# Four graph layers in one kernel: where the attention heads split a tile, and what stands in the joint ahead of them

## The chip, the cores and the metric

The kernel runs on one core of one Trainium2 chip. The core has five engines that work side by side, each through its own list of instructions: TensorE (PE in the rows, its weight loads PEld), VectorE (DVE), ScalarE (ACT), GpSimd (POOL) and SyncE (SP), which here only issues transfers. They meet at semaphores. The metric is the time of one execution on the device in microseconds (us), the median of several runs. The profile is of one further execution, taken by the hardware profiler.

## What is computed

Four layers, each added to its input and normalised row by row, over a graph of N = 1354 nodes with 512 features. The third is the one that matters here, a graph attention with eight heads followed by a small MLP:

```python
Wh = jnp.einsum('nf,hfd->hnd', x, W)
e_src = jnp.einsum('hnd,hd->hn', Wh, a1)
e_dst = jnp.einsum('hnd,hd->hn', Wh, a2)
e = jax.nn.leaky_relu(e_src[:, :, None] + e_dst[:, None, :], ALPHA)
e = jnp.where(adj[None] > 0, e, NEG)
att = jax.nn.softmax(e, axis=-1)
h = jnp.einsum('hnm,hmd->hnd', att, Wh)
...
x = _layernorm(x + _L2_gnn_ref(x, adj, ...), axis=-1)
```

The first two layers are products of the adjacency matrix (the second on its symmetric, degree-scaled form), the fourth is a masked attention over all nodes with query, key and value weights.

## The kernel before

The 1354 nodes are cut into T = 11 tiles of 128 rows, the last of 74. Every engine's list is written out by hand, so its order is the order of the code, and an instruction that waits holds up all that stands behind it on its engine.

The second layer's product `ay` ends in a joint in which x2 (the second layer's output) is turned, projected to `Wh`, and reduced to the two vectors of logits. `ln1` on VectorE norms a tile, keeps x2 plus the bias b4 in `r_x` (L1097), and serves TensorE's turned tiles and logits of the tiles before. On ScalarE the functions `x2T_out`, `row_out` and `wh_out` copy the turned x2, the row of logits of head 0 (`drow`) and the projected rows from PSUM.

Then come eight heads of eleven steps, heads 0 and 1 written out, the other six as three rounds of a loop. Step t of a head is row tile t:

- VectorE (`scores`) makes the scores: a sum of the row of e_dst and the tile's own e_src with the leaky slope (L1205), then mask, negation and minimum in one instruction (L1208). For the three tiles in `SOFT` it makes no sum: there ScalarE rectifies the row (`leaky`, L697), GpSimd's queue adds the other half by an accumulating transfer into the buffer `E` (L511), and VectorE only masks. `AHEAD` says how many steps ahead of its own a soft row is rectified.
- ScalarE (`exps`) takes the exponential (L711), then copies the turned tile before from PSUM (`take_pt`, L681). In step 0 it also scales the head's weights (`wp_hi`, L721).
- TensorE (`heads`) turns the exponentials of tile t by eleven transposes (L1629) and multiplies the turned tile t - 1 with the head's `Wh` in float32 (`weigh`, L1612). Tiles in `SPLIT` go through two float16 parts instead: ScalarE copies the high half (L679), VectorE makes the low one (`turn_lo`, L1173), and the product has three float16 terms (L1605 to L1608).
- VectorE reads the product out in two groups, tiles 0 to 5 (`TA` = 6) in step 9 and tiles 6 to 10 in step 5 of the next head (`take_enc`); a split tile in a group adds three small operations.

Scores of tiles with a sum live in two buffers, soft ones in two others, the exponentials and the turned tiles in two each. SP loads the rows of a head's logits (`load_d`) when the head two before is done, and in the joint the weights of later stages: `w4` for the MLP, `M32` and `w_row` (folded query and key weights) and `wv` and `v_row` for the fourth layer.

## Time and profile before

| | us |
|---|---|
| median of three timed runs | 961.81 |
| lowest and highest of them | 959.81, 964.0 |
| the profiled execution | 961.43 |
| its span, first to last instruction | 959.6 |
| TensorE busy, matmuls | 914.2 |
| weight loads of TensorE | 617.9 |
| VectorE busy | 702.4 |
| ScalarE busy | 445.5 |
| heads, first turn to last | 336.31 to 642.58 |

The heads take about a third of the span. Busy times are shares of an engine, not of a chain: which engine the others wait for is read from the timelines, where each row gives the start and duration of an instruction (or of several equal ones in a row), and in brackets the idle time ahead of it with what ended it.

### The profile page before, as it was taken

The page shows a single profiled execution, that of the slowest core. Times are in us where ns is not written, and L with a number is a line of the kernel's source. Part 1 is how long each engine was busy: PE and PEld are TensorE (multiplying, and loading weights), DVE is VectorE, ACT ScalarE, POOL GpSimd, SP SyncE. Part 2 cuts the span into 40 slices and gives each one's busy share as a digit, 9 for nine tenths or more (in the row PEclk, how much of TensorE's full clock was granted, in tenths as well). Part 3 has the DMA queues.
Part 4 walks back from the last instruction along what each step waited for, and adds up shares of the span by engine and source line. Part 5 has one row for each costly group of instructions (what it writes and reads, how often), then busy time and mean ns, then how long its engine had stood idle before and what let it go on. Part 6 is the DMA issues. An engine that isn't in the chain of part 4 may idle for free.

```text
span 959.6 us, 16169 instructions
## 1 busy us (share of the span) xinstructions
PE 914.2 (95%) x6129; PEld 617.9 (64%) x6129; DVE 702.4 (73%) x1399; ACT 445.5 (46%) x445; POOL 40.2 (4%) x52
## 2 busy tenths in 40 slices
PE   5999999999999889999999999998998999999994
PEld 2444454444455589999999999994545665565541
DVE  5798975217556678999899988967696576776774
ACT  3672450110111278988988988975422212112110
POOL 0010000000000000000100100000000000000000
PEclk9999989999999879999999999999999999999996
DMA  9879020014220263434434333211000011121110
GB/s 356 346 165 344 32 86 2 0 34 156 67 78 29 70 183 96 81 103 103 88 87 102 82 100 63 58 29 58 0 1 1 31 41 42 40 80 40 43 50 17
DMA packets 23228, 81.14 MB, mean 85 GB/s; under 512 B 2611, under 2 KB 4019, under 8 KB 23182
## 3 DMA queue, kind: packets, MB, share of 16 engines
q1 hardware_dynamic: 19150, 61.00, 18.0%
q0 software_dynamic: 4032, 19.52, 10.4%
q8 instruction: 30, 0.49, 0.2%
q14 instruction: 16, 0.13, 0.0%
HBM read 57.08 MB, written 3.91 MB: 64 GB/s over the span
## 4 chain that ended last, share of the span: by engine, by line
PE 76%; DVE 10%; issue 5%; ACT 4%; DMA 3%; SPq 1%; ACTq 0%; POOL 0%; DVEq 0%
PE ps L1512 21%; PE ps L1460 17%; PE ps L1612 15%; PE ps L1629 9%; PE ps L1450 3%; DMA r_s<-in_adjT_dram 3%; PE ps L1659 2%; PE ps L1441 2%; PE ps L1432 1%; PE ps L1760 1%; DVE r_st L1173 1%; ACT r_st L679 1%; DVE bns L956 1%; PE ps L1682 1%; PE ps L1477 1%
## 5 line engine op out<-in xcount | busy, mean ns | idle before, releaser
L1612 PE MATMUL ps<-r_s,r_st 128*128 (+2 forms) x1760 | 200.5, 270 | 0.0
L1612 PEld LDWEIGHTS ps<-r_s,r_st 128*128 128x128 f32 (+1 forms) x1760 | 197.4, 189 | 0.9
L1208 DVE CUSTOM_DVE_ANT_0 r_at<-r_at,r_s 128x1354 f32<-128x1354 f32 x88 | 137.8, 1566 | 6.0 <-issue 3.1
L681 ACT ACTIVATE r_st<-ps 128x1408 f32<-128x1408 f32 x80 | 107.2, 1340 | 40.3 <-PE ps L1629 40.1
L1205 DVE SCALAR_TENSOR_TENSOR r_at<-r_at,es_pair 128x1354 f32<-128x1354 f32 x64 | 104.1, 1626 | 7.5 <-ACT r_at L711 3.4
L1512 PE MATMUL ps<-r_y,r_s 128*128 (+3 forms) x924 | 107.1, 277 | 0.8 <-DVE r_s L1326 0.8
L1512 PEld LDWEIGHTS ps<-r_y,r_s 128*128 128x128 f16 x924 | 69.0, 98 | 38.1 <-DVE r_s L1326 1.0
L1512 PE MATMUL ps<-r_at 128*128 128x512 f16 x363 | 82.7, 387 | 3.1 <-DVE r_at L1356 3.1
L1460 PE MATMUL ps<-r_xs,r_s 128*128 128x512 f16 x363 | 80.2, 385 | 0.0
L1460 PE MATMUL ps<-r_y,r_at 128*128 128x512 f16 x363 | 80.0, 379 | 0.0
L821 ACT ACTIVATE r_s<-r_s,nmax,k 128x1354 f32<-128x1354 f32 x11 | 16.7, 1516 | 119.3 <-DVE nmax L1351 119.3
L1512 PEld LDWEIGHTS ps<-r_at 128*128 128x128 f16 x363 | 35.7, 99 | 45.7 <-issue 3.4
L1629 PE MATMUL ps<-ident,r_s 128*128 128x128 f32 x484 | 61.7, 277 | 3.1 <-ACT r_s L711 3.1
L1460 PEld LDWEIGHTS ps<-r_xs,r_s 128*128 (+1 forms) x363 | 36.1, 100 | 43.9 <-issue 2.2
L711 ACT ACTIVATE r_s<-r_at,nmax 128x1354 f32<-128x1354 f32 x44 | 62.5, 1421 | 0.3 <-DVE nmax L1208 0.3
L711 ACT ACTIVATE r_at<-r_at,nmax 128x1354 f32<-128x1354 f32 x44 | 62.6, 1422 | 0.0
L1460 PEld LDWEIGHTS ps<-r_y,r_at 128*128 (+1 forms) x363 | 35.5, 98 | 41.5
L1629 PE MATMUL ps<-ident,r_at 128*128 128x128 f32 x484 | 61.4, 276 | 0.0
L1629 PEld LDWEIGHTS ps<-ident,r_s 128*128 128x128 f32 x484 | 55.2, 147 | 3.4 <-ACT r_s L711 3.4
L1629 PEld LDWEIGHTS ps<-ident,r_at 128*128 128x128 f32 x484 | 55.3, 147 | 0.2
L1036 DVE SCALAR_TENSOR_TENSOR r_y<-ps,ycol,r_y 128x512 f16<-128x512 f32 x11 | 8.3, 751 | 49.3 <-ACT r_y L623 49.3
L637 ACT ACTIVATE r_xs<-ps 128x512 f16<-128x512 f32 x11 | 6.6, 598 | 74.3 <-PE ps L1537 74.3
(268 smaller groups left out, 1197.3 us busy)
## 6 DMA issues: line engine op xcount, KB each, us to landing
r_at<-r_at POOLq DMA_DIRECT2D x24, 677.0 KB, 5.3
r_st<-in_adj_dram SPq DMA_DIRECT2D x22, 677.0 KB, 4.0
r_at<-e_dst_rows SPq DMA_DIRECT2D x7, 1354.0 KB, 6.1
r_s<-in_adjT_dram SPq DMA_DIRECT2D x3, 2112.0 KB, 21.8
r_st<-in_adj_dram SPq DMA_DIRECT2D x6, 704.0 KB, 9.4
r_xs<-in_adj_dram SPq DMA_DIRECT2D x5, 704.0 KB, 10.7
r_y<-in_xT_dram SPq DMA_DIRECT2D x4, 704.0 KB, 11.7
out_dram<-r_x SPq DMA_DIRECT2D x10, 256.0 KB
```

What stands on the lines that cost most here:

```text
L681: nc.scalar.activation(PT[:, s % 2, :], src, ACT.Copy).then_inc(pt_ready, 1)
L711: nc.scalar.activation(PR[s % 2][:, 0:N], src, ACT.Exp, scale=-1.0, bias=top).then_inc(p_ready, 1)
L821: nc.scalar.activation(S3[:, b, 0:N], S3[:, b, 0:N], ACT.Exp, scale=kc(KAPPA), bias=nmax[:, b:b + 1], accum_out=rs3[:, b:b + 1]).then_inc( ...
L1205: ch(v.scalar_tensor_tensor(out=dst, in0=drow[:, hh, 0, :], scalar=es_pair[:, s:s + 1], in1=drow[:, hh, 1, :], op0=ALU.add, op1=ALU.max))
L1208: v.tensor_tensor_reduce(out=dst, in0=dst, in1=mask[:, t, :], scale=-1.0, scalar=BIG, op0=ALU.add, op1=ALU.min, accum_out=top).then_inc(g_ ...
L1441: last = mm(ps[:, AQ_BANK[t], :], r_at[:, part, j, bass.ts(t, P)], q[:, j, :], start=(j == 0 and part == 0), stop=(j == T - 1 and part == 1))
L1450: last = mm(ps[:, AQ_BANK[t], :], r_at[:, part, j, bass.ts(t, P)], q[:, j, :], start=(j == 0 and part == 0), stop=(j == T - 1 and part == 1))
L1460: last = mm(out_bank, left(a, j), right[:, bb, j, :], start=(j == 0 and part == 0), stop=(j == T - 1 and part == 2))
L1512: last = mm(out, left(a, k), right(bb, k), start=(k == ks[0] and n == 0), stop=(k == ks[-1] and n == 2))
L1612: last = mm(ps[0:w, bank, c0:c0 + HW], PT[:, s % 2, j * P:j * P + w], Wh[:, j, bass.ts(h, 1), :].rearrange("p h d -> p (h d)"), start=(j = ...
L1629: last = tr(ps[:, 3 * (s % 2) + j // KD, bass.ts(j % KD, P)], PR[s % 2][:, bass.ts(j, P)], ident[:])
L1659: last = mm(ps[:, 2 + m, 0:w], w1[:, k, bass.ts(m, P)], encT[:, k, i:i + w], start=(k == 0), stop=(k == KD - 1))
```

## The change

Tile 6 is split instead of tile 1, the soft tiles are 5, 8 and 10 instead of 4, 7 and 9, and a soft row is rectified five steps ahead instead of four. In the joint, ScalarE copies the last turned x2 ahead of the row copies; the first soft row of head 0 is rectified ahead of the last but one copy of projected rows. In every head ScalarE scales the weights in step 1 and VectorE makes their low part in step 3. VectorE's sum of x2 and b4 for the last tile moves from the joint to head 0's last step, and a fill of a PSUM bank from step 1 to step 3. On SP the loads of `M32`, `w_row`, `wv`, `v_row` and `w4` wait for the ninth step of heads 1 and 2.

```diff
-SPLIT = (1,)
-SOFT = (4, 7, 9)
-AHEAD = 4
+SPLIT = (6,)
+SOFT = (5, 8, 10)
+AHEAD = 5
...
-            sp.wait_ge(x2T_ps, T)
-            sp.wait_ge(x2_kept, T)
-            sp.dma_start(w4, w4T.rearrange("(k p) d -> p k d", p=P)).then_inc(ld_mlp, 16)
...
-            sp.wait_ge(wh_ps, T)
+            sp.wait_ge(d_used, 1)
+            load_d(2, 0)
+            sp.wait_ge(g_ready, T + 9)
             sp.dma_start(M32, folded[0:D, :].rearrange("(k p) d -> p k d", p=P)).then_inc(ld_fold, 16)
             sp.dma_start(w_row, folded[D:D + 1, :][0].partition_broadcast(P)).then_inc(ld_fold, 16)
+            sp.wait_ge(d_used, 2)
+            load_d(3, 1)
+            sp.wait_ge(g_ready, 2 * T + 9)
             sp.dma_start(wv, wvT.rearrange("(k p) d -> p k d", p=P)).then_inc(ld_qkv, 16)
             sp.dma_start(v_row, bv[0].partition_broadcast(P)).then_inc(ld_bv, 16)
-            with sp.Fori(1, H // 2) as hp:
+            sp.wait_ge(x2_kept, T)
+            sp.dma_start(w4, w4T.rearrange("(k p) d -> p k d", p=P)).then_inc(ld_mlp, 16)
+            with sp.Fori(2, H // 2) as hp:
...
+            x2T_out(T - 1, 0)
             row_out(0)
-            x2T_out(T - 1, 0)
             row_out(1)
             row_out(2)
-            wh_out(T - 2, 1)
...
+            act.wait_ge(dve_g, 1)
+            leaky(0, SOFT[0])
+            wh_out(T - 2, 1)
...
-                    if t == 0:
+                    if t == 1:
                         h = 2 * hp + hh
...
-                    if t + AHEAD in SOFT:
+                    if t + AHEAD in SOFT and not (first and s == 0):
                         leaky(hp, s + AHEAD)
...
-                v.tensor_tensor(r_x[:, t, :], x2[:, b, :], brow[:], ALU.add).then_inc(x2_kept, 1)
+                if before_end(t, 1):
+                    keep_x2(t, b)
...
+                    if first and s == 3:
                         dve.wait_ge(ed_ps, T)
                         v.memset(ps[64:P, 7, :], 1.0).then_inc(pad_ready, 1)
+                    if first and s == T - 1:
+                        dve.wait_ge(x2_ready, T)
+                        keep_x2(T - 1, 0)
...
+                    if t - 2 in SPLIT:
+                        turn_lo(hp, s - 2)
                     if t == T - 1:
...
-                    if t == 2:
+                    if t == 3:
                         dve.wait_ge(wp_hi, h + 1)
...
-                    if t - 2 in SPLIT:
-                        turn_lo(hp, s - 2)
...
-                    if t == 5 and not (first and hh == 0):
+                    if t == 4 and not (first and hh == 0):
                         dve.wait_ge(o_done, h * T)
```

Line numbers of the changed kernel are higher, by three to six on ScalarE and by ten to sixteen in VectorE's heads.

ScalarE at the joint before, from the last copy of projected rows that stands ahead of the logits' rows to head 0's third exponential (L657 copies the rows of logits, L637 the turned x2, L642 projected rows, L711 is an exponential, L721 scales weights, L697 rectifies, L681 copies a turned tile):

```order
L642 ACTIVATE r_s<-ps,back 128x8x64
L657 ACTIVATE r_at<-ps 128x512 x2
L637 ACTIVATE r_xs<-ps 128x512
L657 ACTIVATE r_at<-ps 128x512 x2
L657 ACTIVATE r_at<-ps 128x330 x2
L642 ACTIVATE r_s<-ps,back 128x8x64
L711 ACTIVATE r_at<-r_at,nmax 128x1354
L642 ACTIVATE r_s<-ps,back 128x8x64
L721 ACTIVATE r_s<-r_s,wh_sc 128x11x64
L697 ACTIVATE r_at<-r_at,es_pair 128x1354
L711 ACTIVATE r_s<-r_at,nmax 128x1354
L681 ACTIVATE r_st<-ps 128x1408
```

The same place of ScalarE's list now, where L640 is the turned x2, L660 the rows of logits, L645 projected rows, L699 the rectified row, L717 an exponential, L683 a copied tile and L727 the scaled weights:

```order
L645 ACTIVATE r_s<-ps,back 128x8x64
L640 ACTIVATE r_xs<-ps 128x512
L660 ACTIVATE r_at<-ps 128x512 x4
L660 ACTIVATE r_at<-ps 128x330 x2
L699 ACTIVATE r_at<-r_at,es_pair 128x1354
L645 ACTIVATE r_s<-ps,back 128x8x64
L717 ACTIVATE r_at<-r_at,nmax 128x1354
L645 ACTIVATE r_s<-ps,back 128x8x64
L717 ACTIVATE r_s<-r_at,nmax 128x1354
L683 ACTIVATE r_st<-ps 128x1408
L727 ACTIVATE r_s<-r_s,wh_sc 128x11x64
L717 ACTIVATE r_at<-r_at,nmax 128x1354
```

The rectified row and the scaled weights no longer stand between the first and the second exponential: one moved ahead of the first, the other behind the copy of tile 0.

VectorE around the low half of the split tile in a head of the loop before (L1205 sum, L1208 mask and minimum, L1173 low half, the rows that only set registers among them):

```order
L1205 SCALAR_TENSOR_TENSOR r_at<-r_at,es_pair 128x1354
L61 REGISTER_ALU
L1207 MEMSET junk 128x1
L1208 ISA r_at,nmax<-r_at,r_s 128x1354
L1208 ISA nmax 128x1
L1173 SCALAR_TENSOR_TENSOR r_st<-ps,r_st 128x1408
L1198 REGISTER_ALU
L1199 ISA
L1207 MEMSET junk 128x1
L1208 ISA r_at,nmax<-r_at,r_s 128x1354
```

VectorE around the same operation now (L1219 sum, L1222 mask and minimum, L1183 low half):

```order
L1222 ISA nmax 128x1
L1212 REGISTER_ALU
L1221 MEMSET junk 128x1
L1222 ISA r_at,nmax<-r_at,r_s 128x1354
L1222 ISA nmax 128x1
L1181 REGISTER_ALU
L1183 SCALAR_TENSOR_TENSOR r_st<-ps,r_st 128x1408
L1219 SCALAR_TENSOR_TENSOR r_at<-r_at,es_pair 128x1354
L61 REGISTER_ALU
L1221 MEMSET junk 128x1
L1222 ISA r_at,nmax<-r_at,r_s 128x1354
```

Before, the low half stood behind a step with a sum and ahead of one without; now it stands behind a step without a sum and ahead of tile 9, which has one.

SP's list behind the mask tiles before (e_dst_rows are the rows of a head's logits in DRAM, L446 loads a head's):

```order
L438 DMA r_xs<-in_w4T_dram 128x2x512
L441 DMA e_dst_rows<-r_s 8x1408
L442 DMA e_dst_rows<-r_s 8x1408
L446 DMA r_at<-e_dst_rows 128x2x1354
L454 DMA r_xs<-folded_weights 128x4x512
L455 DMA r_xs<-folded_weights 128x512
L456 DMA r_at<-in_wvT_dram 128x4x512
L457 DMA r_at<-in_bv_dram 128x512
```

SP's list there now, L442 being a head's rows:

```order
L437 DMA e_dst_rows<-r_s 8x1408
L438 DMA e_dst_rows<-r_s 8x1408
L442 DMA r_at<-e_dst_rows 128x2x1354 x2
L452 DMA r_xs<-folded_weights 128x4x512
L453 DMA r_xs<-folded_weights 128x512
L442 DMA r_at<-e_dst_rows 128x2x1354
L457 DMA r_at<-in_wvT_dram 128x4x512
L458 DMA r_at<-in_bv_dram 128x512
L460 DMA r_xs<-in_w4T_dram 128x2x512
```

The five weight transfers moved behind the rows of head 2 and head 3, and `w4` to their end.

## Rows read from the trace of the kernel before

**Rows 1.** The page: busy us, share of the span, instructions of each engine.

```profile
PE 914.2 (95%) x6129; PEld 617.9 (64%) x6129; DVE 702.4 (73%) x1399; ACT 445.5 (46%) x445; POOL 40.2 (4%) x52
```

**Rows 2.** Heads 1 to 7: length, busy PE, PEld, DVE, ACT, POOL, clock, DMA share, GB/s.

```profile
380.03:642.58 262.55, 260.19 (x2510) 257.87 (x2510) 232.75 (x345) 231.24 (x181) 18.07 (x21) 1.00 0.36 83
```

**Rows 3.** Chain that ended last, in time: start, us, what; a turn, a product.

```profile
400.13 1.21 PE ps L1629 x11
401.34 2.40 PE ps L1612 x22
```

**Rows 4.** Timeline of TensorE: start, us, instruction; head 1's first turn, then head 4.

```profile
380.03 1.37 PE L1629 MATMUL ps<-ident,r_s 128*128 128x128 f32 x11
...
494.07 1.37 PE L1629 MATMUL ps<-ident,r_at 128*128 128x128 f32 x11
...
496.75 1.42 PE L1629 MATMUL ps<-ident,r_s 128*128 128x128 f32 x11
...
500.58 1.37 PE L1629 MATMUL ps<-ident,r_at 128*128 128x128 f32 x11
502.28 0.22 PE L1606 MATMUL ps<-r_s,r_st 128*128 128x130 f16 x1 [0.32 <-DVE r_st L1173]
...
503.26 1.37 PE L1629 MATMUL ps<-ident,r_s 128*128 128x128 f32 x11
```

**Rows 5.** Timelines of ScalarE, VectorE, TensorE in head 4: copies behind two turns.

```profile
499.14 1.33 ACT L679 ACTIVATE r_st<-ps 128x1408 f16<-128x1408 f32 x1
500.51 1.62 DVE L1173 SCALAR_TENSOR_TENSOR r_st<-ps,r_st 128x1408 f16<-128x1408 f32 x1 [0.53 <-ACT r_st L679]
...
514.09 1.37 PE L1629 MATMUL ps<-ident,r_at 128*128 128x128 f32 x11
...
515.49 1.34 ACT L681 ACTIVATE r_st<-ps 128x1408 f32<-128x1408 f32 x1 [0.58 <-PE ps L1629]
```

**Rows 6.** Timeline of VectorE in head 4: a sum and its mask.

```profile
503.55 1.63 DVE L1205 SCALAR_TENSOR_TENSOR r_at<-r_at,es_pair 128x1354 f32<-128x1354 f32 x1
505.22 1.57 DVE L1208 CUSTOM_DVE_ANT_0 r_at<-r_at,r_s 128x1354 f32<-128x1354 f32 x1
```

**Rows 7.** Timelines of ScalarE, VectorE, TensorE at the start of head 0.

```profile
336.51 0.69 ACT L642 ACTIVATE r_s<-ps,back 128x512 f32<-128x512 f32 x1 [0.59 <-PE ps L1512]
337.24 0.90 ACT L721 ACTIVATE r_s<-r_s,wh_sc 128x704 f16<-128x704 f32 x1
338.04 1.41 ACT L697 ACTIVATE r_at<-r_at,es_pair 128x1354 f32<-128x1354 f32 x1
339.35 1.41 ACT L711 ACTIVATE r_s<-r_at,nmax 128x1354 f32<-128x1354 f32 x1
...
337.23 0.08 DVE L1208 DVE_READ_ACCUMULATOR2_ANT nmax<- 128x1 f32 x1
...
340.81 2.61 PE L1629 MATMUL ps<-ident,r_s 128*128 128x128 f32 x11 [3.13 <-ACT r_s L711]
...
351.14 1.38 PE L1629 MATMUL ps<-ident,r_s 128*128 128x128 f32 x11
```

**Rows 8.** Stretches (columns as in rows 2) and a row of TensorE's timeline.

```profile
340.00:350.00 10.00, 9.19 (x44) 9.19 (x45) 6.08 (x8) 5.96 (x5) 0.79 (x1) 0.50 0.98 271
...
733.00:760.00 27.00, 26.15 (x238) 17.20 (x237) 12.14 (x18) 5.99 (x9) 2.31 (x2) 1.00 0.08 27
...
732.54 2.75 PE L1512 MATMUL ps<-r_s,r_y 128*128 128x512 f16 x12 [1.98 <-DVE r_at L1310]
```

**Rows 9.** Timelines of VectorE and TensorE in the joint.

```profile
322.19 0.69 DVE L1097 TENSOR_TENSOR r_x<-r_xs,brow 128x512 f32<-128x512 f32 x1
...
324.36 0.45 PE L1512 MATMUL ps<-wa_parts,r_xs 128*128 128x16 f16 x12 [1.41 <-DVE r_s L1125]
```

**Rows 10.** VectorE's waits (us in total, times, longest), and landings of line L511.

```profile
DVE junk L1207 <- DMA r_at<-r_at: 10.9, 6, 4.6
...
DMA to landing us min/median/max: 5.3/5.3/11.2
```

More of the change, by code:

```diff
@@ L709, in exps @@
                     if first and s == 1:
-                        act.wait_ge(pad_ready, 8)
+                        act.wait_ge(pad_ready, 7)
                     nc.scalar.activation(PR[s % 2][:, 0:N], src, ACT.Exp, scale=-1.0, bias=top).then_inc(p_ready, 1)
@@ L1104, in ln1, with keep_x2 @@
                     take_ed(t - 3, 1 - b)
+            def keep_x2(t, b):
+                v.tensor_tensor(r_x[:, t, :], x2[:, b, :], brow[:], ALU.add).then_inc(x2_kept, 1)
             def x2T_low(t, b):
@@ L1229, in scores @@
                 if first:
-                    ch(v.nop())
+                    for _ in range(1 + 2 * sum(u >= TA for u in SPLIT)):
+                        ch(v.nop())
                 assert ch.n == KG
```

## The prediction

> **What bounds the kernel now.** I read the page first. TensorE is busy for 95% of the span [rows 1], so time can go only where TensorE stands still, waits, or runs at its lower clock. The change touches the eight heads of the third stage and the joint before them, so I then took the heads apart in three views: the chain of waits, the timeline of TensorE, and the timelines of ScalarE and VectorE at the places where TensorE's rows stop following each other. I count heads 0 to 7 and tiles 0 to 10, as the code does; tile 6 is the seventh.
>
> In a head TensorE alternates: it turns tile t (L1629), then multiplies tile t-1 (L1612). The chain shows 1.21 us for a turn and 2.40 for a product, 3.61 together [rows 3]. Tile 10 is narrow, and the distance from tile 0's turn to tile 1's is 2.68 (494.07 to 496.75) [rows 4]. The split tile's product, in float16, takes 0.98 (502.28 to 503.26) [rows 4]. A head without any wait is therefore 2.68 + 9 x 3.61 + (1.21 + 0.98) = 37.36 us. Two waits stand in rows 4. From tile 1's turn to tile 2's there are 3.83 us instead of 3.61, and from tile 2's turn (500.58) to tile 3's (503.26) there are 2.68 instead of 2.19, because the split product starts at 502.28 although the turn ahead of it was over at 501.79. Rows 5 name who is late: VectorE's low half of the split tile (L1173) starts at 500.51, when ScalarE's high half (L679, from 499.14) has ended. ScalarE could have copied 1.40 us after the turn began, as it does in tile 6 of the same head (turn at 514.09, copy at 515.49, after 0.58 us of idling) [rows 5], which would be 498.15. At a head's start it is behind, because the scaled weights (L721) and a rectified row (L697) stand in its queue there.
>
> In head 0 the loss is larger. The second turn starts at 340.81 after 3.13 us of idling, released by the exponential that starts at 339.35 [rows 7]. And from 340 to 350 the granted clock is 0.50, the level of 1.2 GHz [rows 8].
>
> **The change part by part.** The sum is made against the profiled execution's own 961.43 us, of which 959.6 are the span; the median of the three timed runs is 961.81, so the two stand 0.4 apart and I carry no correction.
>
> *Split tile moved from 1 to 6.* Heads 1 to 7 run from 380.03 [rows 4] to the last turn at 642.58, 262.55 us [rows 2]. Without waits that stretch is 7 x 37.36 less the 3.61 after the last turn, 257.91. At stake: 4.64 us. Does the new place wait? Let tile 6's turn start at 0. ScalarE's copy starts at 1.40 and takes 1.33, VectorE's half takes 1.62 [rows 5], and TensorE begins 0.15 after it (500.51 + 1.62 to 502.28): 4.52 in all with the 0.04 between the two. TensorE itself arrives after the turn, tile 5's product and tile 7's turn, at 1.21 + 2.40 + 1.21 = 4.82. That leaves 0.30 to spare. VectorE must be free at 2.77. It is busy 232.75 of the 262.55 us [rows 2], a steady head neither gains nor loses an operation on it, and (262.55 - 232.75) / 7 leaves 4.3 us a head; so it runs ahead and waits there, all the more as step 8, where it does so, needs no sum. Behind the wait stand the sum and mask of tile 9 and all that VectorE does later: the low half is done at 4.39, mask 9 is ready 1.67 + 1.57 later [rows 6] at 7.63, the exponential (1.41 [rows 7]) and the hand-overs on both sides of it (0.04 and 0.05) bring tile 9's turn to 9.13. TensorE is due there at 3.61 + 2.19 + 3.61 = 9.41. It is the tightest place, 0.28 to spare. I take the whole 4.64, with 0 as the other end.
>
> Weight loads (PEld) fill 257.87 of the 262.55 us and matmuls 260.19 [rows 2]; the Trainium skill, page "Trainium Kernel Development and Optimization", section Performance Expectations, holds matmul busy time for a bad measure and the weight loads' share for a good one. By the matmuls 2.36 us could be won here, by the weight loads 4.68, and this trace's own spacing of turns agrees with the second.
>
> *Rectified rows five steps ahead, soft tiles 5, 8, 10.* The same three steps (0, 3, 5) issue the rectified rows, so ScalarE does no more work; each row's transfer on the gpsimd queue has one more step, 3.61 us, to land. A landing takes 5.3 us, and 11.2 at worst [rows 10]. VectorE's waits for it, 10.9 us in all with 4.6 as the longest, in head 0 [rows 10], cost TensorE nothing in heads 1 to 7, where its stops are those above. Cost and gain 0. In head 0, however, that 4.6 would be next in line once TensorE is faster, and there it is taken away too: the row of tile 5 is rectified ahead of the exponentials, and no weights load beside its transfer.
>
> *ScalarE at the joint.* Between the last copy of projected rows (336.51) and the second exponential (339.35) stand the scaled weights (337.24) and a rectified row (338.04) [rows 7]. The first moves to step 1 behind the copy, the second ahead of the first exponential into idle time. The second exponential can then start at 337.24 by ScalarE's queue; by VectorE, whose mask was ready at 337.31 and now comes no later, at 337.35. Gain 339.35 - 337.3 = 2.05; the ends are 0, if another wait stands right behind, and 2.11. TensorE's idle time there shrinks from 3.13 to about 1.1.
>
> *The clock behind that gap.* From 340.81 to 351.14 [rows 7] TensorE ran two turns, one product and the split product in 10.33 us; at 2.4 GHz they take 1.21 + 2.40 + 1.21 + 0.98 = 5.80. Gain 4.53 if the clock stays at 1.00, 0 if it falls all the same. The nearest row for an idle time of about 1 us is at 732.54: there TensorE had idled 1.98, and the clock after it is 1.00 [rows 8]. I take 4.53.
>
> *VectorE at the joint.* The sum of x2 and the bias (L1097, 0.69) leaves the way from the last norm to TensorE's next logits, which waited 1.41 us for VectorE [rows 9], and ScalarE's copy of the last turned tile now precedes the row copies, so that it isn't late either. Between 0 and 0.69; I take 0.3. The addition comes back once in head 0's last step, where VectorE has the 4.3 us of a head as cover; without the cover it costs 0.69 once.
>
> *Loads.* The transfers of the folded weights, value weights and w4 move out of the joint on SP's queue, behind waits for the ninth mask of heads 1 and 2. Behind them in that queue stand the row loads of heads 3 and 4, wanted a head or more later; the weights themselves are wanted after the heads, over 180 us later. Cost 0. Beside a rectified row's transfer they could at worst make it land in 11.2 instead of 5.3 us, as in the joint now; less the added step of 3.61 that is 2.3 us in each of two heads, under the 4.3 that VectorE has to spare. The read-out of tiles 6 to 10 grows by the split tile's three small operations, once on the way behind head 7; between 0 and 0.7, and I take 0 since the MLP's first product covers it.
>
> Sum: 4.64 + 2.05 + 4.53 + 0.3 = 11.5. 961.4 - 11.5 = 949.9.
>
> **Rivals.** *The clock falls again.* The remaining gap of 1.1 us, with the sparse work of the joint before it, may be enough. For it: the joint's gaps did lower it before [rows 8]. Against it: 732.54 [rows 8]. Price: the 4.53 are not won, 954.4. The Trainium skill's page "TensorE: Matmul & The Clock Gate", section A second HAM failure mode, reports micro-idles between groups of matmuls that make the clock swing, which would be this case; the heads' own rows don't show it: with a wait of half a microsecond in each, their clock is 1.00 throughout [rows 2].
>
> *The split still waits.* If ScalarE is late by more than 0.3 at tile 6, or tile 9's turn is late, the wait only moves. Price at the size of now: 954.5. Against it stands the 0.58 us by which ScalarE idles in tile 6 [rows 5].
>
> *VectorE becomes the bound.* It stands still at step 8 for ScalarE's half, and each sum behind it is late. Up to 0.28 that is free; from there it costs in each of eight heads. To end slower than before by 0.5% (966.6) it takes 16.7 / 8 = 2.1 us more, a chain of 11.5 instead of 9.13. Each duration in it would have to be a quarter longer, so it is unlikely.
>
> *The joint stays as it was.* If the second exponential still waits, for a mask or the projected rows, the gap and the clock's fall stay: 4.64 + 0.3 won, 956.5.
>
> **How the numbers follow.** Forecast 0.70 (949.9), clock alone 0.15 (954.4), split alone 0.08 (954.5), both 0.02 (959.0), joint unchanged 0.03 (956.5), VectorE 0.02 (967). The range reaches up to 954.6 and so takes in the clock and the split; downwards it takes 0.4 more from the joint and 1.6 for the spread of the runs before (959.81 against 961.43): 947.9. About 0.5%, 4.8 us, is what a measurement can tell from no change: faster 0.95, same 0.03, slower 0.02.
>
> **What would show it.** In the changed profile the turns of each head should be 2.7, then 3.6 throughout, with one 2.2 from tile 7 to tile 8, 37.4 in all; VectorE should idle 2 to 4 us ahead of its low half, and TensorE not at all. The second turn of head 0 should start about 1 us after the first has ended, with a granted clock of 1.00 up to tile 3. A clock of 0.50 there, a distance of over 3.7 to tile 9's turn, or heads of 38 us make the forecast wrong, each by the term named.

## The result and the profile after

| | before | after |
|---|---|---|
| median, us (six runs each) | 961.24 | 952.43 |
| lowest to highest | 959.81 to 964.0 | 951.24 to 953.97 |
| ratio, 95% interval | | 0.991 (0.9893 to 0.9926) |
| profiled execution; its span | 961.43; 959.6 | 953.97; 952.2 |

The change wins 8.8 us. The forecast was 949.9, a gain of 11.5, in a range of 947.9 to 954.6. The time lies in the range, 2.5 us above the forecast. The heads alone fall that much short; the other stretches miss by less, one of them upwards, and nearly cancel (second profile below). That profile is of a later execution of the same kernel (952.34 us, span 950.5) and shows what belongs to one execution only.

The span falls into four stretches, cut at the start of head 0's first turn, of head 1's first turn and of head 7's last turn:

| stretch, us | before | after | after, second profile | change forecast |
|---|---|---|---|---|
| up to head 0 | 336.31 | 335.07 | 335.08 | -0.3 |
| head 0 | 43.71 | 37.91 | 37.81 | -6.6 |
| heads 1 to 7, to the last turn | 262.55 | 260.43 | 260.43 | -4.6 |
| behind the last turn | 317.02 | 318.75 | 317.22 | 0 |

First the line of the page that answers to [rows 1] (busy us, share of the span, instructions), then that of the stretch of heads 1 to 7, with the columns of [rows 2].

```profile
PE 908.9 (95%) x6129; PEld 613.8 (64%) x6129; DVE 701.1 (74%) x1399; ACT 445.5 (47%) x445; POOL 40.3 (4%) x52
```

```profile
372.99:633.42 260.43, 258.99 (x2511) 258.00 (x2510) 233.48 (x347) 231.07 (x181) 18.07 (x21) 1.00 0.40 95
```

TensorE's weight loads are the same as before (258.00 for 257.87). The stretch itself is 2.12 us shorter and still 2.43 longer than its weight loads. So some wait is left. The timeline of TensorE in the changed kernel, columns as in [rows 4] (turns are now L1644, products L1627, the split one L1621), shows where:

```profile
335.07 1.39 PE L1644 MATMUL ps<-ident,r_at 128*128 128x128 f32 x11 [0.60 <-ACT r_at L717]
338.20 1.42 PE L1644 MATMUL ps<-ident,r_s 128*128 128x128 f32 x11 [1.74 <-ACT r_s L717]
...
341.93 1.37 PE L1644 MATMUL ps<-ident,r_at 128*128 128x128 f32 x11
...
485.97 1.37 PE L1644 MATMUL ps<-ident,r_at 128*128 128x128 f32 x11
...
489.26 1.42 PE L1644 MATMUL ps<-ident,r_s 128*128 128x128 f32 x11 [0.47 <-ACT r_s L717]
...
511.14 1.37 PE L1644 MATMUL ps<-ident,r_s 128*128 128x128 f32 x11
512.35 0.22 PE L1621 MATMUL ps<-r_s,r_st 128*128 128x130 f16 x1
...
513.31 1.37 PE L1644 MATMUL ps<-ident,r_at 128*128 128x128 f32 x11
...
723.58 4.07 PE L1527 MATMUL ps<-r_s,r_y 128*128 128x512 f16 x12 [1.98 <-DVE r_at L1325]
```

At the split tile TensorE waits no longer: from 511.14 to 513.31 there are 2.17 us, as the forecast had it (2.2). But in head 4 the second turn comes 3.29 us after the first, where [rows 4] had 2.68, and ScalarE's exponential is named. Heads 1, 3, 5 and 7 run as forecast; heads 2, 4 and 6, each the first of a round of the loop, do not:

| us from the first turn of a head to that of the next | head 1 | 2 | 3 | 4 | 5 | 6 |
|---|---|---|---|---|---|---|
| before | 37.99 | 38.06 | 37.99 | 38.07 | 37.98 | 38.09 |
| after | 37.39 | 38.22 | 37.37 | 38.18 | 37.36 | 38.16 |

ScalarE's and VectorE's timelines of the changed kernel around the start of head 4, and VectorE's at its split tile (L717 exponential, L683 copy, L699 rectified row; L1222 mask, L1219 sum, L1190 copy of the two heads' scores, L1183 low half):

```profile
483.92 1.43 ACT L717 ACTIVATE r_at<-r_at,nmax 128x1354 f32<-128x1354 f32 x1 [1.67 <-DVE nmax L1222]
485.25 1.33 ACT L683 ACTIVATE r_st<-ps 128x1408 f32<-128x1408 f32 x1
486.48 1.41 ACT L699 ACTIVATE r_at<-r_at,es_pair 128x1354 f32<-128x1354 f32 x1
487.79 1.41 ACT L717 ACTIVATE r_s<-r_at,nmax 128x1354 f32<-128x1354 f32 x1
...
480.16 0.18 DVE L1190 COPY es_pair<-es 128x22 f32 x1 [0.47 <-issue]
480.56 1.63 DVE L1219 SCALAR_TENSOR_TENSOR r_at<-r_at,es_pair 128x1354 f32<-128x1354 f32 x1 [0.23 <-DVE es_pair L1190]
...
483.73 0.08 DVE L1222 DVE_READ_ACCUMULATOR2_ANT nmax<- 128x1 f32 x1
...
510.32 1.62 DVE L1183 SCALAR_TENSOR_TENSOR r_st<-ps,r_st 128x1408 f16<-128x1408 f32 x1 [1.85 <-ACT r_st L681]
```

The same mask of the kernel before, in VectorE's timeline, where head 4's first turn began at 494.07 [rows 4], and VectorE's longest pause in that head:

```profile
489.28 0.08 DVE L1208 DVE_READ_ACCUMULATOR2_ANT nmax<- 128x1 f32 x1
...
516.64 1.57 DVE L1208 CUSTOM_DVE_ANT_0 r_at<-r_at,r_s 128x1354 f32<-128x1354 f32 x1 [1.01 <-issue]
```

Before, VectorE had the first mask of head 4 ready 4.7 us ahead of the turn (494.07 - 489.36); after, 2.2 us (485.97 - 483.81). Its pauses in head 4 were short, 0.53 us ahead of the low half in step 3 [rows 5] and 1.01 us later; now there is one long pause, 1.85 us in step 8, three tiles ahead of the next head. At the start of a round come some 0.9 us more (from 479.69 to 480.56), which the kernel before spent as well, but with the larger lead. With that little lead, the chain on ScalarE (exponential, copy, row, exponential) comes to the light: 483.92 to 489.20 for a turn that TensorE could have begun at 488.6.

The remaining gap in head 0 is 1.74 us for the 1.1 forecast. Its rows answer to [rows 7], ScalarE, then VectorE:

```profile
336.72 1.43 ACT L717 ACTIVATE r_s<-r_at,nmax 128x1354 f32<-128x1354 f32 x1 [1.22 <-issue]
...
336.55 0.08 DVE L1222 DVE_READ_ACCUMULATOR2_ANT nmax<- 128x1 f32 x1
```

The second exponential now begins as soon as its mask is there, 0.6 us earlier than forecast. The first turn came 0.9 earlier than forecast too, so the gap between them is wider. Stretches of the changed kernel that answer to [rows 8], and two waits that answer to [rows 10] (us in total, times, longest; then landings of the rectified rows, L514):

```profile
340.00:350.00 10.00, 10.00 (x93) 10.00 (x93) 9.87 (x14) 9.16 (x8) 0.86 (x1) 1.00 0.23 46
...
720.00:730.00 10.00, 8.02 (x34) 3.99 (x33) 5.27 (x14) 2.46 (x4) 0.00 (x0) 0.83 0.01 2
```

```profile
DVE r_st L1183 <- ACT r_st L681: 14.8, 8, 2.1
...
DMA to landing us min/median/max: 5.3/5.3/10.3
```

The clock is 1.00 behind head 0's gap. In the heads VectorE waits for no landing of a rectified row any more; its long wait is the one for ScalarE's high half, eight times. Between 720 and 730 the clock was 0.83 on average, behind the same wait of 1.98 us that left it at 1.00 before [rows 8]; it is taken up below.

### The profile page after: what moved, and what is told of

It reads as the page before. It is cut to its first block, busy times and chain, and to the rows that moved or that the text cites. A ratio compares the mean times of both kernels' runs of the same rounds, so it can differ in the third digit from the quotient of the medians.

```text
span 952.2 us, 16151 instructions
## 1 busy us (share of the span) xinstructions
PE 908.9 (95%) x6129; PEld 613.8 (64%) x6129; DVE 701.1 (74%) x1399; ACT 445.5 (47%) x445; POOL 40.3 (4%) x52
## 4 chain that ended last, share of the span: by engine, by line
PE 42%; DVE 9%; issue 4%; ACT 3%; DVEq 0%; ACTq 0%
PE ps L1527 18%; PE ps L1627 12%; PE ps L1644 7%; PE ps L1775 1%; PE ps L1674 1%; DVE bns L962 1%; PE ps L1697 1%; DVE r_y L1319 1%; DVE r_x L967 1%; ACT r_st L683 1%; DVE rv L859 1%; DVE r_at L1371 1%; DVE pre L1312 1%; DVE amax L1273 0%; ACT r_s L717 0%
## 5 line engine op out<-in xcount | busy, mean ns | idle before, releaser
L1627 PE MATMUL ps<-r_s,r_st 128*128 (+2 forms) x1760 | 198.2, 269 | 0.0
L1627 PEld LDWEIGHTS ps<-r_s,r_st 128*128 128x128 f32 (+1 forms) x1760 | 195.1, 187 | 0.5
L1222 DVE CUSTOM_DVE_ANT_0 r_at<-r_at,r_s 128x1354 f32<-128x1354 f32 x88 | 137.8, 1566 | 3.1
L683 ACT ACTIVATE r_st<-ps 128x1408 f32<-128x1408 f32 x80 | 106.5, 1331 | 8.1 <-PE ps L1644 8.1
L1219 DVE SCALAR_TENSOR_TENSOR r_at<-r_at,es_pair 128x1354 f32<-128x1354 f32 x64 | 103.9, 1623 | 1.9 <-ACT r_at L660 0.9
L717 ACT ACTIVATE r_at<-r_at,nmax 128x1354 f32<-128x1354 f32 x44 | 62.5, 1422 | 12.6 <-DVE nmax L1222 12.4
L717 ACT ACTIVATE r_s<-r_at,nmax 128x1354 f32<-128x1354 f32 x44 | 62.5, 1422 | 11.3 <-DVE nmax L1222 10.1
L1644 PE MATMUL ps<-ident,r_s 128*128 128x128 f32 x484 | 60.5, 273 | 3.2 <-ACT r_s L717 3.2
L1644 PE MATMUL ps<-ident,r_at 128*128 128x128 f32 x484 | 60.3, 273 | 0.6 <-ACT r_at L717 0.6
L1644 PEld LDWEIGHTS ps<-ident,r_s 128*128 128x128 f32 x484 | 54.1, 145 | 3.8 <-ACT r_s L717 3.8
L1644 PEld LDWEIGHTS ps<-ident,r_at 128*128 128x128 f32 x484 | 54.1, 145 | 1.1 <-issue 1.1
L640 ACT ACTIVATE r_xs<-ps 128x512 f16<-128x512 f32 x11 | 6.6, 597 | 75.1 <-PE ps L1552 75.1
## 6 DMA issues: line engine op xcount, KB each, us to landing
r_xs<-in_adj_dram SPq DMA_DIRECT2D x5, 704.0 KB, 11.5
```

Of the source, the lines that this page charges most:

```text
L683: nc.scalar.activation(PT[:, s % 2, :], src, ACT.Copy).then_inc(pt_ready, 1)
L717: nc.scalar.activation(PR[s % 2][:, 0:N], src, ACT.Exp, scale=-1.0, bias=top).then_inc(p_ready, 1)
L1219: ch(v.scalar_tensor_tensor(out=dst, in0=drow[:, hh, 0, :], scalar=es_pair[:, s:s + 1], in1=drow[:, hh, 1, :], op0=ALU.add, op1=ALU.max))
L1222: v.tensor_tensor_reduce(out=dst, in0=dst, in1=mask[:, t, :], scale=-1.0, scalar=BIG, op0=ALU.add, op1=ALU.min, accum_out=top).then_inc(g_ ...
L1627: last = mm(ps[0:w, bank, c0:c0 + HW], PT[:, s % 2, j * P:j * P + w], Wh[:, j, bass.ts(h, 1), :].rearrange("p h d -> p (h d)"), start=(j = ...
L1644: last = tr(ps[:, 3 * (s % 2) + j // KD, bass.ts(j % KD, P)], PR[s % 2][:, bass.ts(j, P)], ident[:])
```

## The experiments

All ratios are against the kernel before, run beside it on the same chip.

**The joint alone.** The kernel before, with the changed order of ScalarE and VectorE in the joint and the moved loads.

```diff
+            act.wait_ge(dve_g, 1)
+            leaky(0, SOFT[0])
+            wh_out(T - 2, 1)
...
-                    if t == 0:
+                    if s == 1 if first and hh == 0 else t == 0:
```

> The kernel before with the joint's edits alone: ScalarE's order, the first rectified row ahead, the two small VectorE operations moved, the loads in heads 1 and 2. Tile 1 stays split, tiles 4, 7 and 9 soft, rows four steps ahead. Theory of the prediction's sum: the joint's terms stand by themselves, 0.3 + 2.05 + 4.53 = 6.9 us, so about 954.3, heads 1 to 7 at 38.0 us each as before. Rival: in head 0 tile 1's low half, which VectorE makes after mask 3, now binds TensorE: in the changed kernel's trace mask 3 is ready at 343.4, the weights' half and the low half bring it to about 346, against 343.1 when TensorE could multiply tile 1; then some 3 us of the 6.9 are lost again and the time is about 957.

Measured: 957.29 us, ratio 0.9967 (0.9954 to 0.998). TensorE's timeline (L1643 turn, L1620 split product):

```profile
338.29 1.42 PE L1643 MATMUL ps<-ident,r_s 128*128 128x128 f32 x11 [1.68 <-ACT r_s L717]
...
346.58 0.22 PE L1620 MATMUL ps<-r_s,r_st 128*128 128x130 f16 x1 [3.19 <-DVE r_st L1183]
```

Head 0 takes 41.20 us. The gap shrinks as in the changed kernel and the clock holds, but tile 1's split product then waits 3.19 us for VectorE. The rival's time, 957, came out. So head 0's gain in the changed kernel needs both parts: the joint's order, and a split tile that is no longer tile 1.

**The heads alone.** The changed kernel, with joint and loads as before.

```diff
-                    if t == 1:
+                    if s == 0 if first and hh == 0 else t == 1:
...
-                    if t + AHEAD in SOFT and not (first and s == 0):
+                    if t + AHEAD in SOFT:
```

> The changed kernel with the joint and the loads of the kernel before: split tile 6, soft tiles 5, 8, 10, rows five steps ahead, but scaled weights and the first row between head 0's first two exponentials and the weights' transfers beside them. Theory: the heads' part is worth what the two traces differ by from head 1's first turn to head 7's last, 262.55 - 260.43 = 2.1 us, so about 959; in head 0 the idle time of 3.1 us ahead of the second turn and a granted clock of 0.50 behind it, as before. Rival (the prediction's term): 4.6 us, about 956.6. Rival: without the joint's edits nothing, 961.

Measured: 957.43, ratio 0.9956 (0.9939 to 0.9973). Heads 1 to 7, and the second turn of head 0:

```profile
380.50:640.85 260.35, 258.91 (x2510) 257.96 (x2510) 232.88 (x345) 230.49 (x181) 18.03 (x21) 1.00 0.37 83
```

```profile
341.31 0.90 PE L1633 MATMUL ps<-ident,r_s 128*128 128x128 f32 x3 [3.14 <-ACT r_s L711]
```

In the heads 2.2 us are won (260.35 against 262.55), the smaller of the two forecasts, and head 0 is at 43.69 as before. The median moved by 3.2; the interval reaches from 2.6 to 5.9 us, so the median alone would not have told the two apart.

**The gap filled.** The kernel before, with 24 needless turns of the identity into an unused bank behind head 0's first turn, so that TensorE works through the gap.

```diff
+                    if first and s == 0:
+                        for _ in range(24):
+                            tr(ps[:, 6, 0:P], ident[:], ident[:])
```

> The kernel before with 24 more transposes of the identity into a PSUM bank that nothing uses there, between TensorE's first and second turn of head 0: about 2.6 us of work that fills the idle 3.13 us, so the second turn starts where it did. If the idle time is what lowers the clock, the granted clock behind it is 1.00 and the turns and products up to tile 3 are 3.5 to 4.5 us earlier; by the prediction's price alone that gives 956.7. Rival: the row of tile 4 lands at about 351 whatever TensorE does, so tile 4 can't be turned before about 354.4, where it was 354.76; then the clock is 1.00 and the time still within 0.5 us of before. Rival: the clock falls all the same, no change.

Measured: 961.26, ratio 1.0011 (0.9994 to 1.0028). TensorE's timeline (L1629 turn, L1606 split product) and VectorE's:

```profile
340.56 1.42 PE L1629 MATMUL ps<-ident,r_s 128*128 128x128 f32 x11 [0.40 <-ACT r_s L711]
...
347.08 0.22 PE L1606 MATMUL ps<-r_s,r_st 128*128 128x130 f16 x1 [1.41 <-DVE r_st L1173]
...
352.96 1.42 PE L1629 MATMUL ps<-ident,r_at 128*128 128x128 f32 x11 [1.13 <-ACT r_at L711]
...
349.83 0.06 DVE L1207 MEMSET junk<- 128x1 f32 x1 [2.90 <-DMA r_at<-r_at]
```

```profile
340.00:350.00 10.00, 8.19 (x87) 7.77 (x85) 7.06 (x10) 8.24 (x7) 0.84 (x2) 1.00 0.94 269
```

The clock stays at 1.00, and in this profile head 0 is 1.5 us shorter, but the median doesn't move: the low half of tile 1 and the row of tile 4, which lands late beside the loads, are next. The clock's 4.5 us are not to be had by the clock alone.

**The gap filled, and the loads moved.** As above, with SP's list as in the changed kernel.

```diff
+                        for _ in range(24):
...
-            sp.wait_ge(wh_ps, T)
+            sp.wait_ge(d_used, 1)
+            load_d(2, 0)
+            sp.wait_ge(g_ready, T + 9)
```

> As e3, with the weights' transfers moved into heads 1 and 2 as in the changed kernel, so that nothing lands beside the row of tile 4. If clock and row each hide the other, this one gains what e3 does not: clock 1.00, the row landed some 5.3 us after its issue at 339.7, TensorE's fourth turn at about 347.6 instead of 351.14 (it still waits for tile 1's low half, ready at 346.5), 3.5 us in all, about 957.7. Rival: the loads cost nothing and this equals e3.

Measured: 957.88, ratio 0.9972 (0.996 to 0.9983). Head 0 takes 40.79, 2.9 less than in the kernel before, and the median is 2.8 lower. Against the filled gap alone that is 1.4 us in the profiled heads and 3.4 in the medians. The loads, at which the forecast put nothing, are worth about that much, 1.4 to 3.4 us, where the old rows land beside them.

**The row out of the round's start.** The changed kernel, ScalarE's heads written out, each next head's first soft row rectified in step 10.

```diff
-                    if t + AHEAD in SOFT and not (first and s == 0):
+                    if t in (3, 5):
                         leaky(hp, s + AHEAD)
+                    if t == T - 1 and n + 1 < H * T:
+                        leaky(hp, s + 1 + SOFT[0])
```

> The changed kernel with ScalarE's eight heads written out one behind the other, and the first soft row of each next head rectified in step 10 of the head before it instead of between the first two exponentials of the new head. Theory: the 0.83 us that heads 2, 4 and 6 of the changed kernel lose in their first three turns (38.2 us against 37.4 of heads 1, 3, 5, 7) is the chain exponential, copy, row, exponential on ScalarE, and the row is the piece of it (1.31 us from its start to the next exponential) that can be had out of the way: heads 1 to 7 then take 37.4 us each, 2.3 to 2.5 us less in all, and the time is 952.4 - 2.4 = 950.0. Rival: what is late there is the mask that VectorE delivers for the new head's first exponential, so that the row only filled a wait: heads 2, 4 and 6 stay at 38.2 and the time is 952.4 within 0.7.

Measured: 949.24, ratio 0.9885 (0.9866 to 0.9904). Heads 1 to 7, and ScalarE's timeline at head 4's start:

```profile
373.11:631.00 257.89, 257.89 (x2510) 257.65 (x2510) 233.46 (x347) 231.86 (x181) 17.18 (x20) 1.00 0.40 96
```

```profile
481.38 1.42 ACT L699 ACTIVATE r_at<-r_at,es 128x1354 f32<-128x1354 f32 x1
483.07 1.43 ACT L717 ACTIVATE r_at<-r_at,nmax 128x1354 f32<-128x1354 f32 x1 [0.27 <-DVE nmax L1224]
484.40 1.32 ACT L683 ACTIVATE r_st<-ps 128x1408 f32<-128x1408 f32 x1
486.22 1.43 ACT L717 ACTIVATE r_s<-r_at,nmax 128x1354 f32<-128x1354 f32 x1 [0.50 <-DVE nmax L1224]
```

The row now fills the time in which ScalarE waited for the mask, and heads 2, 4 and 6 take 37.4 us. That ScalarE's list is also written out was not tried by itself, but the next run keeps ScalarE's loop and comes to the same time.

**VectorE's copy away.** The changed kernel, VectorE's heads written out, the scores of e_src read where they lie. ScalarE's order stays.

```diff
-                ch(v.tensor_copy(es_pair[:], es[:, bass.ts(hp, 2), :].rearrange("p h t -> p (h t)")))
+                if first:
+                    ch(v.tensor_copy(es_pair[:], es[:, 0:2, :].rearrange("p h t -> p (h t)")))
...
-                        ch(v.scalar_tensor_tensor(out=dst, in0=drow[:, hh, 0, :], scalar=es_pair[:, s:s + 1],
+                        ch(v.scalar_tensor_tensor(out=dst, in0=drow[:, hh, 0, :], scalar=es[:, h, t:t + 1],
```

> The changed kernel with VectorE's eight heads written out one behind the other and without its copy of the two heads' scores at the start of a loop round (0.47 us before it issues, the copy, and 0.23 us behind it before the sum of the new head's first row): the sum and ScalarE's bias read the scores where they lie. ScalarE's order stays, with its row between the first two exponentials. Theory: VectorE's 1.0 us at the start of a round is what makes the first mask of heads 2, 4 and 6 late, and everything behind it on ScalarE: without it these heads take 37.4 to 37.5 us in place of 38.2, and the time is 952.4 - 2.3 = 950.1. Rival: the row on ScalarE is the cause alone; then VectorE's earlier mask changes nothing and the time is 952.4 within 0.7.

Measured: 949.18, ratio 0.9883 (0.9864 to 0.9903). Heads 1 to 7, and VectorE's timeline at head 4's start (the end of head 3, then the first sum):

```profile
372.95:630.92 257.97, 257.97 (x2511) 257.69 (x2510) 232.21 (x344) 231.23 (x181) 18.07 (x21) 1.00 0.41 96
```

```profile
478.57 0.06 DVE L1230 MEMSET junk<- 128x1 f32 x1
478.62 1.63 DVE L1220 SCALAR_TENSOR_TENSOR r_at<-r_at,es 128x1354 f32<-128x1354 f32 x1
```

This gives the same time as the run before, with the row still in ScalarE's step 0. The rival "the row alone" falls: the two engines' pieces stand in one chain, and shortening either is enough. On VectorE two things went at once, the copy and the loop, and their shares were not separated: ahead of the copy stood 0.47 us of issue time at head 4 and 0.45 at head 6. The Trainium skill's page "Runtime: NRT & Kernel Launch", section Instruction fetch mechanics, says that a taken branch to a target outside the pages already fetched stalls the engine, and names this as one reason to write loops out. Those 0.47 us would fit it, but no run here shows that they are such a stall; with the row moved, the loop on VectorE was still there and cost TensorE nothing.

**Both mends.** The two edits together, by their last lines:

```diff
+                    if t == T - 1 and n + 1 < H * T:
+                        leaky(hp, s + 1 + SOFT[0])
...
-            with dve.Fori(1, H // 2) as hp:
+            for hp in range(1, H // 2):
                 scores(hp)
```

> The changed kernel with both mends: VectorE without its copy of the two heads' scores, ScalarE's first row of each head in step 10 of the head before. Theory: each of the two alone already took the wait at the start of heads 2, 4 and 6 away (949.24 and 949.18), both pieces stood in one chain, so that the second adds nothing: 949.2 within 0.5. Rival: each left some of the wait, and together they give 0.5 to 1 us more: 948.4.

Measured: 948.81, ratio 0.9855 (0.984 to 0.987), runs from 948.21 to 950.73; the changed kernel beside it had 952.76, from 951.62 to 954.22.

```profile
373.20:630.85 257.65, 257.65 (x2511) 257.57 (x2510) 232.23 (x344) 232.06 (x181) 17.22 (x20) 1.00 0.40 96
```

Little more comes of it: 0.4 us of the median, 0.24 and 0.32 us of the heads, and the ratios' intervals overlap. This is the fastest version: 4 us ahead of the changed kernel. The heads are now as long as their weight loads are busy, 257.65 against 257.57, and at the forecast's floor, worked out from the spacing of turns (257.91). The Trainium skill, page "Trainium Kernel Development and Optimization", section Performance Expectations, names the busy share of weight loads as a good measure of how close a kernel is to its limit, and this stretch agrees.

**The gap put back.** The changed kernel, with ScalarE's old order at head 0's start.

```diff
-            act.wait_ge(dve_g, 1)
-            leaky(0, SOFT[0])
...
-                    if t == 1:
+                    if s == 0 if first and hh == 0 else t == 1:
```

> The changed kernel with the scaled weights and the first rectified row put back between the first two exponentials of head 0 (ScalarE's order there as before the change). Theory: TensorE then waits 3.0 to 3.2 us for the second turn of head 0 in place of 1.74, the clock falls to 0.50 behind that gap and stays there for some 10 us, as in the kernel before, and head 0 takes 43.7 us in place of 37.9: 952.4 + 5.8 = 958.2. Rival: the clock fell in the kernel before because it had already been at 0.50 from 326.3 to 333.1 us, in the joint ahead; with the joint's shorter wait of the changed kernel the clock holds at 1.00 through the 3 us, and only the gap itself comes back: 952.4 + 1.3 = 953.7.

Measured: 955.08, ratio 0.9941 (0.9925 to 0.9957). The second turn, and the stretch behind it:

```profile
339.09 1.42 PE L1642 MATMUL ps<-ident,r_s 128*128 128x128 f32 x11 [3.04 <-ACT r_s L715]
```

```profile
340.00:350.00 10.00, 10.00 (x63) 9.95 (x62) 9.87 (x13) 6.73 (x6) 0.00 (x0) 0.66 0.32 62
```

The gap is 3.04 us and the clock falls behind it. It stays low for less long than in the kernel before (0.66 on average over these 10 us, there 0.50), and head 0 takes 42.50, 4.6 more than with the gap at 1.74; the gap itself is 1.3 of it. The 3.3 left are the stretch from the second turn to head 1 (38.06 for 34.79). The median lies 2.7 above the changed kernel's, between the two expectations. The theory is borne out in kind, not in size.

**The loads put back.** The changed kernel, with four loads in the joint again.

```diff
+            sp.wait_ge(wh_ps, T)
             sp.dma_start(M32, folded[0:D, :].rearrange("(k p) d -> p k d", p=P)).then_inc(ld_fold, 16)
...
+            sp.wait_ge(d_used, 1)
+            load_d(2, 0)
```

> The changed kernel with four of its five moved weight loads (the mask table, the row of weights, the value weights and their row) issued again in the joint, ahead of the drive rows of head 0; the fifth (w4) stays in the heads. Theory: the rows that the loads then hold up, tiles 4 and 5 of head 0, land about 1 us ahead of their use, as rows are rectified five steps ahead and head 0 runs without the low clock: no more than 0.6 us of it is seen, 952.4 to 953.0. Rival: the row of tile 4 landed only at some 351 us in the kernel before, where the changed kernel wants it at 348; then head 0 waits 2 to 3 us at its fifth turn and the time is 954.4 to 955.4. A run of the kernel before with the gap filled, in which the fifth turn waited 1.13 us for such a row, speaks for the rival.

Measured: 951.48, ratio 0.9907 (0.9889 to 0.9925). Within the error the same as the changed kernel. VectorE's longest wait in 330 to 380, and the stretch ahead of 340:

```profile
DVE r_st L1182 <- ACT r_st L680: 3.5, 1, 3.5
```

```profile
330.00:340.00 10.00, 7.67 (x42) 5.67 (x41) 9.77 (x15) 7.62 (x9) 1.05 (x1) 0.83 0.85 216
```

There is no wait for a landing: with rows five steps ahead the loads do no harm in the joint. So their move was of use beside the old rows (the filled gap shows it) and is not needed beside the new ones. In this profile the clock did fall in the gap of 1.73 us, for 3.4 us.

**Rows four steps ahead.** The changed kernel, one constant.

```diff
-AHEAD = 5
+AHEAD = 4
...
-                    if t + AHEAD in SOFT and not (first and s == 0):
+                    if t + AHEAD in SOFT and not (first and s == 1):
```

> The changed kernel with its rectified rows four steps ahead again, as before the change, and nothing else undone: the rows of tiles 5, 8 and 10 are issued in steps 1, 4 and 6 in place of 0, 3 and 5. Theory from the prediction (the step earlier is worth nothing, as VectorE's waits for a landing never reach TensorE) together with what the written-out heads showed (a row in step 0 makes heads 2, 4 and 6 wait 0.83): the row leaves step 0, these heads take 37.4 to 37.6 us, head 0 is as it was, and the time is 949 to 950, better than the changed kernel. Rival: the rows then land one turn later, VectorE waits for them again (10.9 us in the kernel before), and the chain of low half, sum, mask and exponential behind tile 6, with 0.28 us to spare, is late in each head: 7 x 0.5 to 7 x 1 us more, 955 to 959.

Measured: 957.47, ratio 0.9951 (0.9938 to 0.9965), 4.7 us over the changed kernel beside it. ScalarE's and TensorE's timelines at head 4's start (L727 scaled weights), and VectorE's wait:

```profile
491.49 0.89 ACT L727 ACTIVATE r_s<-r_s,wh_sc 128x704 f16 x1
492.28 1.41 ACT L699 ACTIVATE r_at<-r_at,es_pair 128x1354 f32<-128x1354 f32 x1
493.59 1.41 ACT L717 ACTIVATE r_at<-r_at,nmax 128x1354 f32<-128x1354 f32 x1
...
495.05 1.42 PE L1644 MATMUL ps<-ident,r_at 128*128 128x128 f32 x11 [0.64 <-ACT r_at L717]
```

```profile
DVE junk L1221 <- DMA r_at<-r_at: 4.9, 6, 2.2
```

The theory falls. Heads 1 to 7 take 263.69 us, 3.3 more than in the changed kernel, and head 0 39.03, 1.1 more. The second turn of heads 2, 4 and 6 hardly waits any more, but the third one waits longer in all of heads 1 to 7 (4.63 us behind the second in head 4, for 3.83): the row now stands in step 1, behind the scaled weights and ahead of the third exponential. The waits for landings come back as well, the longest, 2.2 us, in head 0. The rows behind that one, VectorE's low half and TensorE's split product:

```profile
359.64 1.63 DVE L1183 SCALAR_TENSOR_TENSOR r_st<-ps,r_st 128x1408 f16<-128x1408 f32 x1 [1.21 <-ACT r_st L681]
...
361.41 0.22 PE L1621 MATMUL ps<-r_s,r_st 128*128 128x130 f16 x1 [0.67 <-DVE r_st L1183]
```

Even there VectorE then stands another 1.21 us for ScalarE's high half, so it is not the landing that makes TensorE late. The rival's time came out, but what shows in TensorE's rows is the row's place in ScalarE's list, not the landings.

**The split put back.** The changed kernel, one constant.

```diff
-SPLIT = (6,)
+SPLIT = (1,)
```

> The changed kernel with the split tile back at 1 and nothing else undone (rows five steps ahead, joint and loads stay as changed). Theory: the split's place alone carries the gain inside the heads, so that tile 2's turn to tile 3's takes 2.7 again in place of 2.17 and heads 1, 3, 5, 7 lose 0.5 to 0.7 us, heads 2, 4, 6 nothing or little as their first turns wait anyway; head 0 waits some 2 us for VectorE's low half of tile 1, as in the run with the joint alone: 952.4 + 0.6 x 4 + 0 to 1 + 1.9 = 956.7 to 957.7. Rival: the low half waits behind the scaled weights and the row that now stand in steps 0 and 1, and each head loses 1 us or more: 961 and above.

Measured: 963.08, ratio 1.0017 (1.0005 to 1.0028). TensorE's timeline in head 4, then VectorE's (L1183 low half, L1232 its part of the weights):

```profile
503.08 0.23 PE L1621 MATMUL ps<-r_s,r_st 128*128 128x130 f16 x1 [1.33 <-DVE r_s L1232]
...
500.54 1.62 DVE L1183 SCALAR_TENSOR_TENSOR r_st<-ps,r_st 128x1408 f16<-128x1408 f32 x1 [1.30 <-ACT r_st L681]
502.08 0.94 DVE L1232 SCALAR_TENSOR_TENSOR r_s<-r_s,wh_sc 128x704 f16<-128x704 f16 x1
```

The rival is right in size; the edit is not a price of the split's place alone. The split product in float16 needs the two-part weights, VectorE's part of which now comes in step 3, behind the low half; with the split at 1 it is 1.3 us late in every head, which takes 38.9 us. The second turns of heads 2, 4 and 6 wait no longer there (2.67 us behind the first), but each head is also longer than in the changed kernel.

**The changed kernel again.** No edit.

> The changed kernel as it is, beside the three others on one chip, for the direct comparison: 952.4 within 0.5. In its profile the clock is expected to fall at the same gaps in some executions and not in others: if the fall behind the 1.98 us wait at 723.58 us is due to the change, it stands in this profile too, and if it is due to the moment, it may be gone, with the stretch behind head 7 then 317.0 us in place of 318.8.

Measured: 952.76, ratio 0.9901 (0.9886 to 0.9916). Behind head 7 the second profile takes 317.22 us and its clock holds where the first one's fell:

```profile
720.00:730.00 10.00, 8.02 (x54) 4.52 (x52) 5.68 (x14) 3.03 (x5) 0.00 (x0) 1.00 0.01 2
```

So the 1.5 us behind head 7 belong to one execution, not to the change. A smaller piece does stay: 317.22 against 317.02, for the read-out that the split tile makes longer.

## Why the prediction was right, and where it was not

The time came out in the range, and the clock's term in head 0 carried about half of the gain, as argued. But the heads won less than half of what was forecast, and the range held only because it reached up to rivals that did not take place; that part is luck. By the prediction's own signs, heads of 38 us were to speak against the split's term, and three of the seven are 38.2. VectorE's idle time ahead of the low half is 1.7 to 2.1 us, at and below the lower end of the 2 to 4 it named.

**Split tile moved: mis-sized.** Forecast 4.64, measured 2.12 (262.55 to 260.43 in both profiles). The new place itself doesn't wait, as worked out: 2.17 from turn to turn, and tile 9's turn in time in spite of the 0.28 to spare. (The 4.52 in that working adds up to 4.54, so 0.28 to spare and not 0.30; nothing hangs on it.) What failed is the step from VectorE's 4.3 us of idle time in a head to the conclusion that it runs ahead. The sum of its idle time was about right (3.9 us a head in the changed kernel), its place was not looked at: with the split at 6 VectorE has its pause shortly ahead of the next head. The step that was left out is the start of a round, with the copy on VectorE and the row on ScalarE: 0.8 us in each of heads 2, 4 and 6, together the missing 2.5. With either piece out of the way the stretch takes 257.89 and 257.97, and the forecast's floor was 257.91. So the chain at the round's start is shown by runs; that the pause's place is what took the lead is read from the timelines, and no run moved it alone.

**Rows five steps ahead: right in the sum, wrong as a rule.** The forecast gave it nothing. With the other parts in place, going back to four steps costs 4.7 us. VectorE's waits for landings come back, and as the prediction held they hardly reach TensorE; the cost is that the row then meets the scaled weights in step 1, of which the prediction says nothing. And the old split with everything else new is slower than the kernel before. The parts of this change have no prices of their own.

**ScalarE at the joint: 2.05 forecast, 1.4 measured** as a shorter gap (3.13 to 1.74 and 1.66). VectorE's mask releases the exponential, as the forecast said; that the first turn would come earlier and so lengthen the wait was overlooked. From the start of the span to head 0's second turn the two terms at the joint together were forecast at 2.35 and came out at 2.6 and 2.7 (340.81 to 338.20 and 338.10).

**The clock behind the gap: right.** From the second turn of head 0 to head 1 the time fell from 39.22 to 34.79, by 4.43 of 4.53. The gap put back brings the fall back, and the gap filled takes it away. The whole 4.5 us come only with the other parts, though: with the joint alone head 0 won 2.5 us for gap and clock together, as tile 1's product then waited. And the row it was argued from, a wait of 1.98 us with the clock at 1.00, was one draw: the same wait was followed by a fall in the first profile of the changed kernel.

**VectorE at the joint: 0.3 forecast, 0.6 measured.** The logits wait 0.80 us for 1.41. The rest of the 1.2 us up to head 0 is not put down to the change: the last 24 projections ahead of head 0 (L1512) took 7.28 us in the profile of the kernel before and 6.11 in that of the filled gap, whose joint is the same, and the granted clock stood at 0.50 for 6.8 us around them in the one (from 326.3) and for 3.4 in the other.

**Loads: right here.** No cost, and put back no cost either. **Read-out: 0.2** of 0 to 0.7.

Of the rivals, none took place as told. The clock held in head 0, and the split itself doesn't wait; the price of a wait in the heads, 954.5, was near to what happened, but for a wait at another place. Nearest in mechanism was the rival that VectorE becomes the bound: it named the pause in step 8 and the late sums behind it. It priced them only for a kernel slower than before (967, chance 0.02), and not for a loss in three heads.

## What to carry to other kernels

An engine's idle time in a repeated step is a lead that it builds up; moving its pause to a later step takes the lead from whatever comes next, so work out the lead at each place where a new round begins, and not only the sum. Where several engines stand in one chain, as VectorE's copy and ScalarE's row did, any one of them shortened is enough, and the second brings next to nothing. Parts of a change that cover for each other can't be priced one by one: put each back by itself, and the sum of the effects shows by how much. Here the medians moved by 2.7, -1.0, 4.7 and 10.3 us, together about twice what the whole change wins.

## What the runs showed of the hardware

How TensorE's clock answers to one wait is no fixed thing near 2 us. Over the fourteen profiles (each read from the timeline and the granted clock in the wait and behind it):

| wait of TensorE | profiles that had it | clock fell to 0.50 in it, or up to 1.3 us behind it |
|---|---|---|
| 3.09 to 3.10 us, late in the fourth layer (931.68 in the changed kernel) | 14 | 14 |
| 3.04 to 3.14 us, head 0's second turn | 3 | 3 |
| 3.19 and 2.66 us, tile 1's split product in head 0 | 2 | 1, behind the shorter one |
| 1.98 us, ahead of the fourth layer's value products (723.58 in the changed kernel) | 14 | 3 |
| 1.66 to 1.74 us, head 0's second turn | 9 | 1 |
| 1.52 or 1.73 us, in the stage behind the heads (651.78 in the changed kernel) | 14 | 0 |

The same program did both at the 1.98 us wait. A fall there cost 1.7 us: from that wait's end to the one late in the fourth layer there are 208.1 us in the three profiles that had it and 206.4 in the other eleven. That in head 0 of the kernel before cost 4.4. In the joint, with waits of 1.4 us at most, the clock fell in ten of the fourteen profiles. The four without a fall there are four of the five that had one at a wait of 1.6 to 2.7 us later. What decides between two executions stays open. One row at 1.00 or at 0.50 is therefore a chance, not a rule.
